# Expert gates repeated over the partitions by DMA instead of by TensorE, SiLU kept in PSUM, and the first lot's gate arithmetic placed two tiles earlier

**Profile.** One profiled execution on the slowest core, in us unless ns is written; L12 is line 12 of the kernel. 1 busy time (PEld: TensorE's weight loads), 2 busy tenths in 40 slices (PEclk: granted clock), 3 DMA queues, 4 the chain that ended last, 5 costly groups with the idle time before them and its releaser, 6 DMA issues.

```text
span 543.5 us, 6727 instructions; the slowest of 8 cores (540.3 to 543.5 us)
## 1 busy us (share of the span) xinstructions
PE 491.3 (90%) x2062; PEld 324.0 (60%) x2062; DVE 406.2 (75%) x612; ACT 257.0 (47%) x426; POOL 346.4 (64%) x324
## 2 busy tenths in 40 slices
PE   7786769999999998767999999998999899889796
PEld 5453436565665644326667777776776567657675
DVE  3799996979898887494789867766777588855434
ACT  2254424254433524013545566644455735436896
POOL 2569658999999999800565676767585656565000
PEclk9898989999999999895999999999899999989899
DMA  8910101010101001000000000000000000000001
GB/s 220 268 53 0 40 0 40 1 39 2 39 1 39 1 0 40 0 1 0 1 2 0 1 2 1 1 1 0 2 1 1 0 2 1 1 1 1 0 1 39
DMA packets 3410, 11.42 MB, mean 21 GB/s; under 512 B 560, under 2 KB 1488, under 8 KB 3120
## 3 DMA queue, kind: packets, MB, share of 16 engines
q1 hardware_dynamic: 2816, 10.68, 6.6%
q10 hardware_dynamic: 432, 0.28, 0.2%
q0 software_dynamic: 128, 0.04, 0.1%
HBM read 10.47 MB, written 0.52 MB: 20 GB/s over the span
## 4 chain that ended last, share of the span: by engine, by line
PE 67%; DVE 18%; issue 6%; ACT 4%; POOL 3%; DMA 1%; DVEq 0%; ACTq 0%; POOLq 0%
PE bank L1195 10%; PE bank L1362 8%; PE bank L1364 8%; PE bank L1363 8%; PE bank L1216 6%; PE bank L1393 3%; PE bank L1120 2%; PE bank L1103 2%; DVE work L1932 2%; DVE work L1940 1%; PE bank L1277 1%; PE bank L1572 1%; DVE work L1644 1%; PE bank L1136 1%; PE bank L1250 1%
## 5 line engine op out<-in xcount | busy, mean ns | idle before, releaser
L645 POOL TENSOR_TENSOR h_lo<-work,h_hi 128x512 fp32r<-128x512 f32 x81 | 104.4, 1291 | 110.8 <-ACT h_hi L882 100.2
L966 ACT ACTIVATE work<-bank,vec 128x512 f32<-128x512 f32 x81 | 55.6, 687 | 88.8 <-PE bank L1364 88.4
L1932 DVE SCALAR_TENSOR_TENSOR work<-bank,vec,work 128x512 f32<-128x512 f32 x72 | 54.0, 750 | 37.0 <-ACT work L966 27.4
L1362 PE MATMUL bank<-t_hi,w_lo 128*128 128x512 f32 x162 | 79.2, 489 | 0.0
L530 POOL TENSOR_TENSOR work<-work 128x1024 f32<-128x1024 f32 x23 | 61.4, 2686 | 10.8 <-PE bank L1213 6.3
L1364 PE MATMUL bank<-t_hi,w_hi 128*128 128x512 f32 x162 | 65.7, 406 | 0.0
L1363 PE MATMUL bank<-t_lo,w_hi 128*128 128x512 f32 x162 | 65.7, 405 | 0.0
L1940 DVE TENSOR_TENSOR work<-work,bank 128x512 f32<-128x512 f32 x72 | 49.5, 688 | 18.7 <-PE bank L1393 14.6
L882 ACT ACTIVATE h_hi<-work 128x512 fp32r<-128x512 f32 x81 | 50.6, 625 | 13.2 <-DVE work L1940 12.1
L530 POOL TENSOR_TENSOR x<-work 128x1024 f32<-128x1024 f32 x26 | 51.7, 1988 | 1.4 <-POOL b_part L554 0.3
L1711 DVE TENSOR_TENSOR work<-bank,work 128x512 f32<-128x512 f32 x36 | 24.2, 688 | 18.4 <-PE bank L1195 11.9
(11 more groups left out here) (325 smaller groups left out, 1079.9 us busy)
## 6 DMA issues: line engine op xcount, KB each, us to landing
xT<-in_keys_x SPq DMA_DIRECT2D x8, 512.0 KB, 4.0
x<-in_token_x SPq DMA_DIRECT2D x1, 1792.0 KB, 11.7
x<-in_w_moe SPq DMA_DIRECT2D x1, 1728.0 KB, 14.4
x<-in_token_x SPq DMA_DIRECT2D x1, 512.0 KB, 9.7
tern_w<-in_tern_w SPq DMA_DIRECT2D x1, 512.0 KB, 3.8
out<-work SPq DMA_DIRECT2D x4, 128.0 KB, 2.0
w_l<-in_w_l SPq DMA_DIRECT2D x1, 458.0 KB, 12.0
shape_c<-in_shape_c SPq DMA_DIRECT2D x1, 384.0 KB, 8.4
```

The lines of the kernel that those rows point to most:

```text
L645: pl.tensor_tensor(h_lo[v % DEEP][:], hid[v % DEEP], h_hi[v % DEEP][:].bitcast(F32), ALU.subtract).then_inc(s("h_lo_done"), 1)
L966: a.activation(silu[v % DEEP], bank[:, v % 2, :], ACT.Silu, bias=vcol("b1", u) if u < PAIRS else vcol("sb1")).then_inc(s("silu_done"), 1)
L1362: mm(to, w_lo[:, blk, :], hi, start=start, stop=False)
L1932: v_.scalar_tensor_tensor(upb[v % DEEP], bank[:, 2 + v % 2, :], vcol("b3", u), silu[v % DEEP], ALU.add, ALU.mult).then_inc(s("up_done"), 1)
```

**Timings so far.**

| what | value |
|---|---|
| median of 3 runs | 545.22 us |
| the profiled execution, its own time | 545.34 us |
| its span on the slowest core, and over the 8 cores | 543.5 us, 540.3 to 543.5 us |
| busy: PE, DVE, ACT, POOL | 491.3, 406.2, 257.0, 346.4 us |
| chain of waits that ended last: PE, DVE, ACT, POOL, DMA | 67%, 18%, 4%, 3%, 1% of the span |
| two SiLU (L966) one unit apart, in the timeline | start at 382.18 and 385.38 us |
| query products (L1711) of the last but one attention tile | start at 209.07, 212.12 and 214.57 us |
| query products (L1711) of the last attention tile | start at 229.66, 235.02, 239.42 and 245.75 us |
| granted PE clock, 245 to 260 us | 0.55 of full speed |
| a DMA issue of 512 KB (`tern_w`) | 3.8 us from issue to landing |

**Reference program.**

```python
logits = xf @ gate_w.T
scores = sigmoid(logits)
_, topk_idx = top_k(logits + expert_bias, 2)
topk_w = take(scores, topk_idx); topk_w = topk_w / (topk_w.sum(-1) + 1e-10)
gatew = (one_hot(topk_idx, 16) * topk_w[..., None]).sum(1)      # tokens x 16
for e in range(16):                                             # 64 hidden each
    h = silu(xf @ w1[e].T + b1[e]) * (xf @ w3[e].T + b3[e])
    y = y + gatew[:, e:e + 1] * (h @ w2[e].T + b2[e])
hs = silu(xf @ sw1.T + sb1) * (xf @ sw3.T + sb3)                # shared expert
y = y + hs @ sw2.T + sb2
```

**Modification.**

- The selection matmul is gone. The turned gates go to a DRAM scratch (`gate_rows`), and one DMA a unit reads two rows back, each repeated over 64 partitions, into one of four SBUF slots (`spread`), in fp32. All these DMAs are issued by SyncE, in order.
- The up product takes the spread gate in place of the SiLU; the SiLU is written over its own PSUM bank, one of three that rotate (0, 1, 4), and the second product reads it there. A gate matmul of unit v waits for the second product of unit v-3.
- The gates are turned as fp32, without the split in three parts; the experts' down bias is one fp32 matmul a tile over 16 rows in place of three bf16 ones. The two memsets of the parts on GpSimd are gone.
- The first lot's gate arithmetic stands ahead of the query products of the last two attention tiles, and its turn after the first window sums of the last tile.

The diff, cut to its core:

```diff
@@ -244,31 +238,29 @@
         n_gate = max(lot_chunks) * E
         g_a, g_b, g_c = (room(i * n_gate, n_gate) for i in range(3))
         g_s, g_t = (room(3 * n_gate + i * max(lot_chunks), max(lot_chunks)) for i in range(2))
-        at_parts = 3 * n_gate + 2 * max(lot_chunks)
-        N_PARTS = (NF - 1) * CH * PARTS * KP
-        g_all = room(at_parts, N_PARTS // 2).bitcast(BF16)
-        assert at_parts + N_PARTS // 2 <= 3 * T
-        gate_room = Carver(sb("late_gates", [P, 3 * CH * E + 2 * CH + CH * PARTS * KP // 2]))
+        assert 3 * n_gate + 2 * max(lot_chunks) <= T
+        gate_room = Carver(sb("late_gates", [P, 3 * CH * E + 2 * CH]))
         late_a, late_b, late_c = (gate_room.take(CH * E) for _ in range(3))
         late_s, late_t = (gate_room.take(CH) for _ in range(2))
-        late_part = gate_room.take(CH * PARTS * KP // 2).bitcast(BF16)
-        g_part = [g_all[:, CH * a * PARTS * KP:CH * b * PARTS * KP] for a, b in LOTS[:2]] + [late_part]
-        FIRST, FOUR = LOTS[0][1], LOTS[0][1] + 4
-        def gates_at(t):
-            base = 4 * T - FIRST * TILE // 2 if FIRST <= t < FOUR else 6 * T if t < FIRST else 6 * T - (FOUR - FIRST) * TILE // 2
-            return base + t * TILE // 2
-        gateT = [room(gates_at(t), TILE // 2).bitcast(BF16) for t in range(NF)]
-        assert gates_at(FOUR - 1) + TILE // 2 <= 5 * T and gates_at(NF - 1) + TILE // 2 <= 7 * T + TILE
+        gates = [room(2 * T + 64, lot_chunks[0] * E), room(T + TILE + 64, lot_chunks[1] * E), late_a]
+        FIRST = LOTS[0][1]
+        TURNS = [(a + i, a + i + 1)[:min(2, b - a - i)] for a, b in LOTS for i in range(0, b - a, 2)]
+        FIRST_TURNS = (FIRST + 1) // 2
+        turned_gates = [room(4 * T + k * P, P) for k in range(len(TURNS))]
+        gate_rows = nc.dram_tensor("gate_rows", (NF, E, TILE), F32).ap()
+        expert_rows = [room(6 * T + k * TILE, TILE)[0:E, :] for k in range(2)]
+        SLOTS = 4
+        spread = [t[:, k * TILE:(k + 1) * TILE] for t in (single[1], prod[1]) for k in range(2)]
         DEEP = 3
         LAG = 3
         AHEAD = 6
         at_kv = 7 * T + 7 * TILE
-        silu = [room(7 * T + (1 + k) * TILE, TILE) for k in range(DEEP)]
+        silu_shared = room(7 * T + TILE, TILE)
         upb = [room(at_kv + k * TILE, TILE) for k in range(DEEP)]
         hid = [room(at_kv + (DEEP + k) * TILE, TILE) for k in range(DEEP)]
...
@@ -327,9 +319,8 @@
         AFTER = EVAC + 4
         SPREAD = 5
         NROOT = NF - 2
-        TURNS = [(t, t + 1) for t in range(LOTS[1][0], LOTS[1][1] - 1, 2)] + [(NF - 2,), (NF - 1,)]
-        SIDE = [("bias", 0, 0, False), ("turn_gates", 0, 23, SPARE), ("turn_gates", 1, 24, SPARE),
-                ("turn_gates", 2, 25, SPARE), ("turn_gates", 3, 70, SPARE), ("gam", 0, 46, SPARE),
+        SIDE = [("bias", 0, 0, False), ("turn_gates", 2, 23, SPARE), ("turn_gates", 3, 24, SPARE),
+                ("turn_gates", 4, 25, SPARE), ("turn_gates", 5, 65, SPARE), ("gam", 0, 46, SPARE),
                 ("centre5", 0, 32, SPARE), ("var5", 0, 36, SPARE), ("rs5", 0, 41, SPARE), ("centre5", 1, 43, SPARE),
                 ("x", 0, 45, SPARE), ("var5", 1, 46, False), ("z", 0, 50, SPARE), ("rs5", 1, 51, SPARE), ("x", 1, 53, SPARE),
...
@@ -369,8 +360,8 @@
         x_act = [taps, n5_sq]
-        GATE_OPS = 24
-        GATES_FROM, GATES_OVER = (None, 1, 62), (None, 20, 8)
+        GATE_OPS = 19
...
@@ -462,12 +453,19 @@
             return single[(BLOCK - WANT - r) % 2]
-        def gate_bank(b, tiles=2):
-            return bank[0:PARTS * KP, b, 0:tiles * TILE // 2].bitcast(BF16)
-        def two_gates(t):
-            return room(gates_at(t), TILE).bitcast(BF16)[0:PARTS * KP, :]
+        def gate_bank(v):
+            return bank[:, (0, 1, 4)[v % 3], :]
+        def up_bank(v):
+            return bank[:, 2 + v % 2, :]
+        def spread_unit(n):
+            return n // PAIRS * UNITS + n % PAIRS
+        def slot_in(n):
+            return s(f"spread_in{n % SLOTS}"), 16 * (n // SLOTS + 1)
...
@@ -485,12 +483,53 @@
                 if b == 1:
                     sp.dma_start(x1[:, T:], io["token_x"][:, T:]).then_inc(s("foreign_in"), 16)
-                    sp.dma_start(sel_raw[0:PARTS * KP, :], io["sel"]).then_inc(s("spread_in"), 16)
-                    sp.dma_start(b2_raw[0:PARTS * KP, :], io["b2"]).then_inc(s("spread_in"), 16)
+                    sp.dma_start(b2_raw[0:E, :], io["b2"]).then_inc(s("b2_in"), 16)
                     sp.dma_start(w_l1[:], io["w_l1"]).then_inc(s("l1_w_in"), 16)
             sp.wait_ge(s("window_ps"), 2 * (CH * (NF - 2) + 2))
             sp.dma_start(tern_w[:], io["tern_w"].rearrange("p (b n) -> p b n", n=P)).then_inc(s("tern_in"), 16)
+            def store(k):
+                if k < FIRST_TURNS:
+                    sp.wait_ge(s("first_turned"), k + 1)
+                else:
+                    sp.wait_ge(s("spare_read"), reads_before(step_of["turn_gates", k], SPARE) + 1)
+                for j, t in enumerate(TURNS[k]):
+                    sp.dma_start(gate_rows[t].rearrange("e (c k) -> c e k", c=CH),
+                                 turned_gates[k][j * CH * E:(j + 1) * CH * E, :]).then_inc(s(f"rows_stored{k}"), 16)
+            def rows_of(t):
+                k = [t in tiles for tiles in TURNS].index(True)
+                sp.wait_ge(s(f"rows_stored{k}"), 16 * len(TURNS[k]))
+                ge(sp, s("down_done"), UNITS * (t - 2) + 1)
+                sp.dma_start(expert_rows[t % 2], gate_rows[t]).then_inc(s(f"rows_in{t % 2}"), 16)
+            def spread_gates(n):
+                t, u = divmod(n, PAIRS)
+                if n >= SLOTS:
+                    sp.wait_ge(s("up_done"), spread_unit(n - SLOTS) + 1)
+                elif n % 2 == 0:
+                    sp.wait_ge(*((s("window_ps"), 2 * (CH * (NF - 1) + 1)) if n == 0 else (s("xo_done"), CH * NF)))
+                pair = gate_rows[t, 2 * u:2 * u + 2, :].rearrange("e (o k) -> e o k", o=1)
+                sem, _ = slot_in(n)
+                sp.dma_start(spread[n % SLOTS], pair.broadcast_to([2, P // 2, TILE])).then_inc(sem, 16)
+            for k in range(FIRST_TURNS):
+                store(k)
+            sp.wait_ge(s("place_done"), LATE * (NF - 1 - NO))
+            for n in range(PAIRS * NF):
+                t, u = divmod(n, PAIRS)
+                if n and u == 0:
+                    for k, tiles in enumerate(TURNS[FIRST_TURNS:], FIRST_TURNS):
+                        if t == tiles[0]:
+                            store(k)
+                if u == 0:
+                    rows_of(t)
+                spread_gates(n)
...
@@ -599,12 +621,6 @@
                         early_outer(1)
             for t in range(NO, NF):
                 turned_outers(t)
-            pool.wait_ge(s("z_ps"), NF)
-            pool.wait_ge(s("window_ps"), 2 * CH * (NF - 1))
-            pl.memset(g_all, 0.0).then_inc(s("g_zero"), 1)
-            pl.memset(late_part, 0.0).then_inc(s("g_zero"), 1)
             def split_tokens(t):
...
@@ -815,8 +831,9 @@
             for t in range(NF):
                 more = t + 1 < NF
+                if t == NF - 2:
+                    gate_scores(0)
                 if t == NF - 1:
-                    gate_scores(0)
                     split_tokens(0)
                 ahead = t + 2 < NF
...
@@ -828,6 +845,11 @@
                     weights_high(1)
                 if t:
                     evac_xo(t - 1)
+                if t == NF - 1:
+                    for k in range(FIRST_TURNS):
+                        n = CH * E * len(TURNS[k])
+                        act.wait_ge(s("first_turn_ps"), k + 1)
+                        a.activation(turned_gates[k][0:n, :], bank[0:n, 2 + k, 0:P], ACT.Copy).then_inc(s("first_turned"), 1)
                 if ahead and t >= NO:
                     evac_values(t + 2)
...
@@ -867,10 +887,6 @@
                     act.wait_ge(s("decay_step"), 1)
                     a.activation(decay1[:], a_exp[:], ACT.Exp, scale=-1.0).then_inc(s("decay_step"), 1)
-            act.wait_ge(s("gateT_ps"), 1)
-            a.activation(two_gates(0), gate_bank(2), ACT.Copy).then_inc(s("gateT_done"), 1)
-            act.wait_ge(s("gateT_ps"), 2)
-            a.activation(gateT[2][0:PARTS * KP, :], gate_bank(3, 1), ACT.Copy).then_inc(s("gateT_done"), 1)
             evac_logits(NF - 2)
...
@@ -962,9 +978,12 @@
                         square7(i)
                 if v < UNITS * NF:
                     act.wait_ge(s("gate_ps"), v + 1)
-                    ge(act, s("up_done"), v + 1 - DEEP)
-                    a.activation(silu[v % DEEP], bank[:, v % 2, :], ACT.Silu,
-                                 bias=vcol("b1", u) if u < PAIRS else vcol("sb1")).then_inc(s("silu_done"), 1)
+                    if u < PAIRS:
+                        a.activation(gate_bank(v), gate_bank(v), ACT.Silu, bias=vcol("b1", u)).then_inc(s("silu_done"), 1)
+                    else:
+                        ge(act, s("up_done"), v + 1 - UNITS)
```

(136 more changed lines are left out.)

7 lines of the change are left out of this document (removed).

**Predicted.** TensorE or what feeds it was taken to set the time. From 545 us, 7.5 us at the end of the attention and 16 us in the experts' stage were taken off: 521.5 us, range 511 to 533.

**Effect.** The edit cost 25.5% of the run time.

The changed kernel takes 684.27 us (median of 9 runs, 681.98 to 710.45) against 545.34 us before (10 runs): the ratio is 1.255, with a 95% interval of 1.2528 to 1.2572. The run of 710.45 us is a slow one, in which the cores of one die had a granted clock of 0.80 to 0.82, and the ratio leaves it out. The profiled execution took 684.82 us and its slowest core has a span of 683.0 us, against 543.5 us before.

The account below looks back on a forecast made before the run.

Parts of the forecast that it names:

- the price of the repeating read: Experts' stage: 256 KB a unit should keep up, since 512 KB took 3.8 us.
- strongest way to the other side: Experts' stage: a repeated read over 3.4 us of the queue makes units follow the DMA, about 552 us; slower 0.05.
- The depth of four slots: Experts' stage: four slots leave some 8 us for each repeating read, so the DMAs should keep up.
- The end of the attention: Last attention tile: gate arithmetic moved into VectorE's idle stretch, 16.1 us become about 8.3, so 7.5 us saved.
- The experts' stage: Experts' units: selection and bias matmuls and waits saved, 24.5 us together, of which 16 us were counted.
- TensorE's bare time: Experts' stage: 72 selection matmuls 17 us, their waits up to 5 us, bias matmuls 2.5 us; together 24.5 us.
- The down bias: Experts' stage: 27 bias matmuls of 0.235 us less 9 of about 0.43, so 2.5 us saved.
- 8.5 us off for VectorE: Experts' stage: VectorE, 89% busy in a stage 24 us shorter, takes over, so 16 of 24.5 us were counted.

**Why the prediction was wrong.**

**The main cause: a DMA whose outermost dimension is 2 keeps only about two of the 16 DMA engines busy.** The step that failed is the price of the repeating read. The prediction had said that 256 KB a unit would keep up, because 512 KB took 3.8 us in the trace of before. It took the price of a DMA from its bytes. But that load, of `tern_w`, has 128 partitions outermost, and the repeating read has 2 rows outermost and 64 copies within. In the changed kernel such reads moved 51 GB/s, so 5.1 us each, also while nothing was being issued; the DMA engines were busy 0.13 of 16, so 2.1 engines, and two units stood 5.2 us apart in place of 3.2: the experts' stage grew by 140.3 us. With each read issued as two DMAs that have 64 outermost, and nothing else changed in the work, the data moved at up to 170 GB/s and the kernel took 535.99 us in place of 684.27. With 128 different rows in the slow shape it took 685.9 us, so reading one row 64 times is not what costs. TensorE's granted clock was lower too, 0.83 from 260 to 620 us, but TensorE did not set the pace: it was busy 267.34 of these 360 us and waited for VectorE's product, which waited for the read.

The Trainium skill states this, in DMA: Bandwidth & Descriptors, section "Why a DMA increments its semaphore by 16 and not by 1": a DMA is spread over the largest number up to 16 that divides the slowest dimension larger than 1 of both its access patterns. That is 2 for the pair and 16 for a row repeated 64 times; by that rule the traces agree (0.13 of the 16 engines busy with the pair, 0.60 in a stretch of 3 us with the halves). The page's specifications give about 27 GiB/s for one engine, so two would move 256 KB in 4.5 us, an estimate from that page; measured were 5.06 us for an issue in a full queue and 51 GB/s.

**The prediction's strongest way to the other side**, that the units follow the DMA, came true. It had the right condition, a read of over 3.4 us, but two grounds of which neither is the cause: that rows are read 64 times over (different rows cost the same), or that the transfers slow VectorE and GpSimd (VectorE's up product took 750 ns before and after, GpSimd's low part 1.29 and 1.30 us). Its chance was small, 0.05 for slower, and its price was too low: 552 us, with no length given for the read, where 5.06 us a read gave 684 us. Units that follow a serial queue take at least 72 times the read, one for each pair of experts in each of the nine tiles: 72 x 5.06 = 364 us alone is more than the whole stage of 252 us before. That product could have been set beside the stage as soon as the shape was priced.

**The depth of four slots** did not help. The prediction had counted 8 us of room for each read. Slots hide a latency; they do not raise the rate of reads that take 5.06 us each, one behind the other.

**The end of the attention** was forecast to save 7.5 us, and the first experts' matmul moved from 250.67 to 250.27 us. The prediction put the arithmetic into the 6.44 us in which VectorE stood idle ahead of the last tile's first query product, and counted nothing for it there. The step that failed is that it would be free once it left the last tile's chunks: ten of the nineteen operations did go into that idle stretch, and nine went ahead of the query products of the tile before, where GpSimd had products in flight from 198 to 218.9 us with hardly a break. The last tile did go faster, 9.15 us between its first and its last query products in place of 16.09. But products of two SBUF operands took 1.6 to 2.0 us beside GpSimd and not 0.36, and the last tile began 6.35 us later. With all of the arithmetic ahead of the last tile's first product, where GpSimd comes to rest, the experts started 7.8 us earlier and the kernel (with the read in two halves) went from 535.99 to 527.71 us. Against the kernel before, the experts then start 9.5 us earlier, where 7.5 us were forecast: a gain of that kind was there, and the place of nine operations gave it back. The forecast's own sum was loose as well. It took 8.3 us for the pace of the tile before, but its query products start at 205.06, 209.07, 212.12 and 214.57 us, which is 9.51 us and would have made the saving 6.6 us.

**The experts' stage without the read's fault** gained 6.2 us (252.0 to 245.8), not the 16 us forecast or the 24.5 us of TensorE's bare time. Most of what is missing to 16 is one term, sized from the rows. The down bias was counted as 2.5 us saved, with 0.235 us for a bf16 matmul and 0.43 for the fp32 one. The starts show otherwise, in the timelines of the kernel before and of the one with the read in two halves, from the matmul ahead of the bias to the last of the three behind it:

```profile
290.16 0.40 PE L1409 MATMUL bank<-t_lo,cmat_r 128*128 128x512 f32 x1
290.40 0.82 PE L1411 MATMUL bank<-work,b_part 96*128 96x512 bf16 x3
...
291.53 0.40 PE L1364 MATMUL bank<-h_hi,w_hi 128*128 128x512 f32 x1
```

```profile
286.27 0.40 PE L1412 MATMUL bank<-t_lo,cmat_r 128*128 128x512 f32 x1
286.60 1.12 PE L1414 MATMUL bank<-work,b_c 16*128 16x512 f32 x2
...
288.22 0.40 PE L1380 MATMUL bank<-h_hi,w_hi 128*128 128x512 f32 x1
```

The stretch is 1.37 us long before and 1.95 us with the fp32 bias, which shows as two; it is the same within 0.02 us in all nine tiles. Six matmuls in 1.37 us are 0.23 us each, so the three bf16 ones cost 0.69 us. What remains of 1.95 us behind three others is 1.26 us for the fp32 one. Nine tiles lose about 5.2 us (9 x 0.58) where 2.5 were to be won. That puts TensorE's bare saving at about 17 us in place of 24.5, worked out and not measured by itself. The prediction had taken 8.5 us off for VectorE; off 17 us, that would have left about 8, and 6.2 were measured. How much VectorE really took back stays open: it was busy 49.21 and 47.22 of 60 us with the reads in two halves, and what bounded each unit there was not tried.

With the read in two halves the kernel is still 14.5 us above the 521.5 us forecast. Of that, 9.8 us are in the experts' stage (6.2 us gained, not 16) and 5.8 us at the end of the attention (the first experts' matmul moved from 250.67 to 248.96 us, 1.7 us and not 7.5); what follows the stage became 1.5 us shorter, which no step had forecast.

**What to carry to other kernels.**

Price a DMA by its shape before its bytes: look at the outermost dimension of both sides, and if it is small, as with two rows each repeated over 64 partitions, issue one DMA for each row so that the repeated dimension is outermost. A long issue on the queue is no proof that issuing is slow: look whether the data go on moving at the same rate while nothing is issued. Then set the number of reads times the time of one beside the stage they feed; more slots do not help where that product is too large. When VectorE work is moved into a gap, look at what GpSimd does in that gap: small products of two SBUF operands took over four times as long beside it, and an idle TensorE of 10.8 us behind them undid the gain.

**What the runs showed of the hardware that I had not expected.**

- DMAs of 256 KB, as 2 x 64 pieces of 2 KB, moved at 51 GB/s, two packets in flight. Their issue took 0.5 to 0.7 us with few ahead and 5.06 us in a full queue. Two of 128 KB, 64 pieces outermost, took about 0.6 us of the queue each and landed 2.9 us behind their issue.
- The fp32 matmul over 16 rows cost TensorE about 1.26 us, against 0.69 us for three bf16 ones over 96 rows.
- TensorE at 0.74 busy (267.34 of 360 us) had a granted clock of 0.83, against 1.00 in the stretch of before where it was busy 58.88 of 60 us. In the stage with the slow reads, matmuls stood 0.43 us apart at 380 us, right after an idle stretch of 3.5 us, and the granted clock from 379 to 384 us was 0.50, the lower of its two levels (1.2 GHz); at full clock before they stood 0.23 us apart.
